# Attention probabilities stored as two 64-row rectangles, and the bias windows of rows 64 to 127 loaded without their first 64 columns

## The chip, the cores and the metric

The kernel runs on one core of a Trainium2 chip. The metric is the device time of one execution in microseconds (us). Three runs of the kernel before gave 3012.86, 2994.27 and 3012.19 us, a median of 3012.19 us; a fourth execution, the profiled one, took 3002.64 us.

## The reference, cut to what matters

The program computes one decoder layer for 8 sequences of 512 rows by 256 numbers: self attention with relative positions, cross attention over 1601 context rows, and a feed-forward part whose operands are rounded to four-bit blocks. Only the self attention matters here. It has 16 heads of 16 numbers, and the distance between key and query is clipped to 20 on both sides:

```python
idx = jnp.clip(pos[None, :] - pos[:, None], -MAX_REL, MAX_REL) + MAX_REL
rk2 = rel_k[idx]
rv2 = rel_v[idx]
attn1 = jnp.einsum('bhqd,bhkd->bhqk', q, k)
attn2 = jnp.einsum('bhqd,qkd->bhqk', q, rk2)
attn = jax.nn.softmax((attn1 + attn2) / scale, axis=-1)
w1 = jnp.einsum('bhqk,bhkd->bhqd', attn, v)
w2 = jnp.einsum('bhqk,qkd->bhqd', attn, rv2)
```

So for one query row only 40 key columns have a distance of their own (the band); left of them and right of them the relative term is constant.

## The kernel before

The eight sequences ("batches") are worked one after the other in a loop that is written for each of five engines, and the engines keep in step by semaphores. A batch's attention has four tiles `t` of 128 query rows, and a tile four groups `g` of `HG = 4` heads. The order of work on each engine is written out by hand; no scheduler changes it.

The band lies on a diagonal: row `p` of a tile needs columns `p` to `p + 39` of a window of `WIN = 168` columns. An engine can't shift each partition by another amount, so the kernel turns diagonals into columns by way of DRAM. It writes rows with one pitch and reads them back with another: the scratch tensors `bias_scr` and `prob_scr` are written or read with a pitch of `WIN = 168` on one side and `SKEW = 169` on the other.

For every group SP (the queue that issues these DMAs, in order) does the following in `attn_tile` (lines 685 to 701):

- `load_window` (lines 590 to 601) reads the biases for the group two ahead from `bias_scr` into `Wn`, 128 rows by 4 heads by 168 columns. It waits until VectorE has used the window that is overwritten and until the two writes to `bias_scr` have landed.
- `load_q` (line 578) fetches the next tile's queries, and `store_eb` (line 587) writes the next tile's bias right of the band, which GpSimd has made in `far_edge`. The last tile of a batch has neither.
- `store_probs` (lines 673 to 677) waits until ScalarE has written the group's four heads of probabilities into `P` and writes 128 rows by 4 heads by 168 columns to `prob_scr`.
- `load_band` (lines 679 to 683) waits until the store of the group before has landed (`p_stored`) and reads that group's band, 40 columns per row, into `Pband`.
- In the tiles 0 and 1, `store_band` (line 510) writes the band of biases for the tile two ahead, 128 rows by 16 heads by 40 columns.

`P` and `Wn` each hold two groups (by `g % 2`). ScalarE's `exps` (lines 1091 to 1103) writes a group's probabilities into `P` and has to wait until the store of the group two earlier has landed; VectorE's `bias` (lines 1375 to 1386) adds a window to the scores in PSUM and waits for `win_loaded`. The window's view `Wz` reaches over columns beside the 168 loaded ones, and these margins have to be zero. The space is used for other things in the rest of the batch, so GpSimd's `margins` (lines 808 to 811) sets them to zero once per batch, near the end of the batch before, around `finish(3)`, the last rounding step of the feed-forward part.

TensorE computes scores two groups ahead, transposes the probabilities and weighs the values. The rest of a batch (cross attention, feed-forward, the next batch's preparation) follows, and in it the keys are read back by three DMAs to 48, 48 and 32 partitions (line 661, by `LOADS_K`).

The lines to keep in mind:

```python
sp.dma_start(Wn[:, (g % 2) * HG:(g % 2 + 1) * HG, 0:WIN],
             bias_scr[t, g * HG:(g + 1) * HG, 0:128 * WIN]
             .rearrange("h (p r) -> p h r", r=WIN)).then_inc(win_loaded[g % 2], 16)
...
LOADS_K = ((0, 3), (3, 6), (6, 8))
...
sp.dma_start(Kp[lo * HD:hi * HD, :, :], k_scr[0:(hi - lo) * HD]).then_inc(k_loaded, 16)
```

Of the kernel before, what the change touches and what calls it, by code (L numbers as in the profile page):

```python
# [21 lines left out]
NB, S, E, H, HD = 8, 512, 256, 16, 16  # L22
T = S // 128
# [3 lines left out]
BAND = 2 * MAX_REL  # L27
# [39 lines left out]
WEIGH_AT = 2  # L67
EMPTY_AT = 3
DVE_EVAC = 1
STORES = 2 * PARTS + 16  # L70
# [20 lines left out]
def build(nc, bass, mybir, d, out):  # L91
# [5 lines left out]
    with ctx:  # L97
# [446 lines left out]
        def _(sp):  # L544
# [45 lines left out]
            def load_window(nb, t, g):  # L590
                m = (nb * T + t) * NG + g
                if t or g > 1:
                    sp.wait_ge(scores_biased, (m - 1) * HG + 1)
                    sp.sem_inc(waits_alone, 1)
                sp.wait_ge(eb_stored[g], 16 * (T * nb + t + 1) + 1)
                sp.sem_inc(waits_alone, 1)
                sp.wait_ge(bias_stored[t], 16 * (nb + 1) + 1)
                sp.sem_inc(waits_alone, 1)
                sp.dma_start(Wn[:, (g % 2) * HG:(g % 2 + 1) * HG, 0:WIN],  # L599
                             bias_scr[t, g * HG:(g + 1) * HG, 0:128 * WIN]  # L600
                             .rearrange("h (p r) -> p h r", r=WIN)).then_inc(win_loaded[g % 2], 16)

# [69 lines left out]
            def batch(b, final):  # L672
                def store_probs(t, g):
                    sp.wait_ge(probs_ready, (b * T + t) * H + (g + 1) * HG + 1)
                    sp.sem_inc(waits_alone, 1)
                    sp.dma_start(prob_scr[t, g * HG:(g + 1) * HG, 0:128 * WIN].rearrange("h (p r) -> p h r", r=WIN),
                                 P[:, (g % 2) * HG:(g % 2 + 1) * HG, t * 128:t * 128 + WIN]).then_inc(p_stored[g % 2], 16)

                def load_band(t, g):
                    sp.wait_ge(p_stored[g % 2], 16 * ((b * T + t) * 2 + g // 2 + 1) + 1)  # L680
                    sp.sem_inc(waits_alone, 1)
# [26 lines left out]
                sp.sem_inc(waits_alone, 1)  # L708
                sp.wait_ge(p_stored[1], 16 * T * 2 * (b + 1) + 1)
                sp.sem_inc(waits_alone, 1)  # L710
# [27 lines left out]
            for k in range(2):  # L738
                sp.wait_ge(win_loaded[k], 16 * T * 2 * NB + 1)
            for g in range(NG):  # L740
# [6 lines left out]
        def _(pool):  # L747
# [59 lines left out]

            def margins(g):
                if g == 0:
                    pool.memset(Wz[:, 0:NFAR], 0.0).then_inc(margins_zero, 1)  # L810
                pool.memset(Wn[:, g * HG:(g + 1) * HG, WIN:WP], 0.0).then_inc(margins_zero, 1)

            def pads(nb):
# [43 lines left out]
            pool.wait_ge(m_act, 4 + 1)  # L857
            margins(0)
            margins(1)
            pads(0)  # L860
            def batch(b, final):
# [93 lines left out]
                if not final:  # L955
                    pool.wait_ge(quant_v, NQ0 + (b + 1) * QPB + 1)
                    pool.sem_inc(waits_alone, 1)
                    margins(0)
                finish(3)
                if not final:  # L960
                    margins(1)
                    far_edge(b + 1, 0, 2)
# [15 lines left out]
        def _(act):  # L978
# [107 lines left out]
            def batch(b, final):  # L1086
# [4 lines left out]
                def exps(t, h):  # L1091
# [3 lines left out]
                    if j == 0 and (t or g > 1):  # L1095
                        act.wait_ge(transposed, (m - 1) * HG + 1)
                        act.wait_ge(mass_mul, m)
                        act.wait_ge(p_stored[g % 2], 16 * (tile * 2 + g // 2) + 1)
                    if t == 0 and h == 0:
# [144 lines left out]
        def _(dve):  # L1244
# [125 lines left out]
            def batch(b, final):  # L1370
# [4 lines left out]
                def bias(t, h):  # L1375
# [4 lines left out]
                    if j == 0:  # L1380
                        dve.wait_ge(win_loaded[g % 2], 16 * (tile * 2 + g // 2 + 1) + 1)
                    dve.wait_ge(scores_ready, u + 2)
# [27 lines left out]

                dve.wait_ge(margins_zero, 3 * (b + 1) + 1)
                dve.sem_inc(waits_alone, 1)
# [696 lines left out]
```

## Time and profile before

| what | us |
|---|---|
| three runs | 3012.86, 2994.27, 3012.19 |
| median of the three | 3012.19 |
| the profiled execution | 3002.64 |
| its span in the trace | 3000.8 |
| median of a store of probabilities, from issue to landing | 5.1 |

The profiled execution's time is 1.8 us longer than its span, which runs from the first to the last instruction. A batch takes some 359 us, of which the attention takes about 95. Names such as L676 are lines of the kernel printed above. PE is TensorE, DVE VectorE, ACT ScalarE and POOL GpSimd; SP is the engine that issues DMAs, and an SP row's duration is the time that the issuing instruction took, not the transfer. The DMA share is the busy share of the 16 DMA engines; it can pass 1 where an engine's packets overlap in the record.

### The profile page before, as it was taken

To read this page: it belongs to the slowest core of one execution; us is meant where nothing else is said; L and a number is where in the kernel's file an instruction comes from. 1 tells how busy PE (TensorE), PEld (TensorE's weight loads), DVE (VectorE), ACT (ScalarE), POOL (GpSimd) and SP (SyncE) were. 2 spreads that over 40 slices of the span, in tenths; PEclk is the share of its full clock that TensorE was granted. 3 is DMA by queue.
4 is the path that set the end of the run, shared out by engine and by line. 5 is a ranking of instruction groups with operands and counts; after the bars stand their busy time and mean duration, and the time that the engine had idled before them with its cause. 6 is when DMAs were issued, how large, how long until landed. Compare 5 with 4: busy or idle time off the path is not lost.

```text
span 3000.8 us, 49455 instructions
## 1 busy us (share of the span) xinstructions
PE 2558.5 (85%) x14884; PEld 1748.6 (58%) x14884; DVE 1702.6 (57%) x3890; ACT 1168.4 (39%) x2089; POOL 1218.4 (41%) x977
## 2 busy tenths in 40 slices
PE   3687899878998889978999789987899878997777
PEld 1365567555665556655566565665566555665545
DVE  5736644665446664566646665366644666456625
ACT  1236333462234622345333542336323462234511
POOL 2543344433544245342553425443344434434222
PEclk8799999998999989999999999999999999999989
DMA  8608200781018700295005930069100880029500
GB/s 243 135 10 199 59 1 14 169 189 30 1 36 180 185 1 1 78 178 145 1 8 104 195 95 1 8 141 199 53 1 18 174 192 17 1 69 181 127 1 7
DMA packets 471337, 258.35 MB, mean 86 GB/s; under 512 B 211870, under 2 KB 467126, under 8 KB 468022
## 3 DMA queue, kind: packets, MB, share of 16 engines
q1 hardware_dynamic: 437990, 249.32, 35.4%
q10 hardware_dynamic: 33024, 5.24, 1.7%
q8 instruction: 139, 2.28, 0.3%
q14 instruction: 184, 1.51, 0.2%
HBM read 129.15 MB, written 125.35 MB: 85 GB/s over the span
## 4 chain that ended last, share of the span: by engine, by line
PE 58%; DMA 11%; DVE 9%; issue 8%; SPq 7%; ACT 4%; POOL 3%; ACTq 0%; DVEq 0%; POOLq 0%
PE PS L1609 53%; DMA prob_scr<-arena 9%; PE PS L1612 5%; SPq L599 2%; SPq L587 1%; DVE arena L479 1%; ACT arena L1102 1%; SPq L578 1%; ACT arena L1109 1%; SPq L682 1%; DVE ss L1484 1%; POOL rstd L429 1%; SPq L510 1%; DVE arena L1313 1%; ACT arena L1158 1%
## 5 line engine op out<-in xcount | busy, mean ns | idle before, releaser
L1609 PE MATMUL PS<-arena 128*17 128x128 f32 (+7 forms) x6656 | 758.1, 315 | 153.7 <-ACT arena L1102 139.4
L1609 PEld LDWEIGHTS PS<-arena 128*17 128x17 f32 (+2 forms) x6656 | 502.2, 125 | 349.6 <-ACT arena L1102 156.8
L1612 PE MATMUL PS<-ident,arena 128*128 128x128 f32 (+1 forms) x3312 | 534.4, 291 | 102.4 <-DVE arena L1306 31.0
L1612 PEld LDWEIGHTS PS<-ident,arena 128*128 128x128 f32 (+1 forms) x3312 | 399.3, 148 | 280.5 <-issue 118.3
L1385 DVE CUSTOM_DVE_ANT_0 PS<-PS,arena 128x512 f32<-128x512 f32 x512 | 346.6, 708 | 237.3 <-DMA arena<-bias_scr 163.0
L1102 ACT ACTIVATE arena<-PS,nmax 128x512 f32<-128x512 f32 x512 | 344.5, 700 | 204.4 <-DMA prob_scr<-arena 169.0
L429 POOL TENSOR_TENSOR crn<-crn,mhalf 128x8 f32<-128x8 f32 (+1 forms) x208 | 373.2, 1800 | 116.7 <-DVE crn L1294 115.2
L1609 PE MATMUL PS<-cwk,arena 128*128 128x512 f32 (+1 forms) x832 | 410.3, 617 | 2.6 <-ACT arena L995 2.6
L990 ACT ACTIVATE arena<-PS 128x512 f32<-128x512 f32 (+1 forms) x208 | 124.1, 597 | 558.6 <-PE PS L1609 558.6
L876 POOL TENSOR_TENSOR arena<-arena,mass_mask 128x512 f32<-128x512 f32 x128 | 163.8, 1279 | 392.7 <-ACT arena L1102 357.1
L1109 ACT ACTIVATE arena<-PS 128x512 f32<-128x512 f32 x384 | 237.2, 619 | 10.4 <-PE PS L1609 9.2
L1609 PEld LDWEIGHTS PS<-cwk,arena 128*128 128x128 f32 (+1 forms) x832 | 160.1, 196 | 128.7 <-issue 115.4
L429 POOL TENSOR_TENSOR rn<-rn,mhalf 128x16 f32<-128x16 f32 x32 | 92.9, 2905 | 294.3 <-DVE rn L1486 294.3
L1292 DVE TENSOR_REDUCE css<-arena 128x8 f32<-128x512 f32 (+1 forms) x208 | 141.8, 682 | 86.2 <-ACT arena L1000 85.8
L1313 DVE TENSOR_TENSOR arena<-arena,crn 128x512 f32<-128x512 f32 (+1 forms) x208 | 142.7, 686 | 60.0 <-POOL crn L429 57.9
L775 POOL TENSOR_TENSOR arena<-tail_mask,arena 128x512 f32<-128x512 f32 x128 | 133.4, 1047 | 104.2 <-DMA bias_scr<-arena 87.8
L429 POOL TENSOR_TENSOR crs<-crs,mhalf 128x1 f32<-128x1 f32 (+1 forms) x104 | 63.9, 614 | 266.4 <-DVE crs L1285 266.4
L429 POOL TENSOR_TENSOR rstd<-rstd,mhalf 128x4 f32<-128x4 f32 (+1 forms) x48 | 44.6, 930 | 251.8 <-DVE rstd L442 168.2
L1609 PE MATMUL PS<-cwq,arena 128*128 128x512 f32 x256 | 121.7, 620 | 14.4 <-DVE arena L1479 7.2
L1000 ACT ACTIVATE arena<-arena 128x512 f32<-128x512 f32 (+1 forms) x208 | 131.1, 630 | 3.5
L1609 PE MATMUL PS<-wdT,arena 128*128 128x256 f32 (+1 forms) x384 | 99.1, 400 | 33.9 <-ACT arena L1201 24.1
L1609 PE MATMUL PS<-arena,w 128*128 128x512 f32 x256 | 118.2, 607 | 7.2 <-DVE arena L1527 7.2
(161 smaller groups left out, 3528.0 us busy)
## 6 DMA issues: line engine op xcount, KB each, us to landing
arena<-bias_scr SPq DMA_DIRECT2D x128, 336.0 KB, 4.4
prob_scr<-arena SPq DMA_DIRECT2D x128, 336.0 KB, 5.1
bias_scr<-arena SPq DMA_DIRECT2D x128, 256.0 KB, 5.6
q_scr<-arena SPq DMA_DIRECT2D x128, 128.0 KB
arena<-q_scr SPq DMA_DIRECT2D x128, 128.0 KB, 5.7
arena<-k_scr SPq DMA_DIRECT2D x16, 768.0 KB, 12.0
arena<-prob_scr SPq DMA_DIRECT2D x128, 80.0 KB, 4.0
arena<-far_scr SPq DMA_DIRECT2D x16, 546.0 KB, 7.9
```

What stands on the lines that cost most here:

```text
L429: pool.tensor_tensor(x, x, mhalf[0:x.shape[0], 0:x.shape[1]], ALU.pow).then_inc(done, 1)
L775: pool.tensor_tensor(Eb[:, eb_slot(t, g), :, :], tail_mask[:].unsqueeze(1).broadcast_to([128, HG, 128]), bcast(Rb[:, t, g * HG:(g + 1) * H ...
L876: pool.tensor_tensor(prod[:], P[:, (g % 2) * HG:(g % 2 + 1) * HG, t * 128 + BAND:t * 128 + BAND + 128], mass_mask[:].unsqueeze(1).broadcas ...
L990: act.activation(kns[0:n, j % 4, :], bank(6, parts=n), ACT.Copy).then_inc(kc_ready, 1)
L1000: act.activation(csq[0:crows(j % CT), j % 2, :], kns[0:crows(j % CT), j % 4, :], ACT.Square)\
L1102: act.activation(P[:, (g % 2) * HG + j, PAD:PAD + S], bank(j), ACT.Exp, bias=nmax[:, j:j + 1], scale=-1.0).then_inc(probs_ready, 1)
L1109: act.activation(PTs[:, pt_slot(t, h), :], bank(t_bank(t, h)), ACT.Copy).then_inc(pt_copied[0], 1)
L1292: st(dve.tensor_reduce(css[0:n, j % 2, :], csq[0:n, j % 2, :].rearrange("p (h c) -> p h c", c=XD), AX.X, ALU.add))
L1313: dve.tensor_tensor(k, k, bcast(crn[0:n, j % 2, :], XD), ALU.mult).then_inc(cs_ready, 1)
L1385: dve.tensor_tensor_reduce(out=bank(j), in0=bank(j), in1=Wz[:, at:at + S], scale=-0.25, scalar=BIG, op0=ALU.add, op1=ALU.min, accum_out=nm ...
L1609: return pe.matmul(o, l, r, start=start, stop=stop, **kw)
L1612: return pe.transpose(o, i, ident[0:i.shape[0], 0:i.shape[0]])
```

## The change

The store of probabilities becomes two DMAs. Rows 0 to 63 write columns 0 to 103 of the window, and rows 64 to 127 write columns 64 to 167. The 40 columns of each row's band lie within these. The load of a bias window becomes two DMAs as well: rows 0 to 63 load all 168 columns, rows 64 to 127 only columns 64 to 167. The 64 columns beside these are set to zero by GpSimd in `margins`, once per batch for each of the two halves of `Wn`, with a wait on either side. The semaphore counts that belong to these DMAs double.

```diff
+HP = 64
+HWIN = HP + BAND
...
-                sp.dma_start(Wn[:, (g % 2) * HG:(g % 2 + 1) * HG, 0:WIN],
-                             bias_scr[t, g * HG:(g + 1) * HG, 0:128 * WIN]
-                             .rearrange("h (p r) -> p h r", r=WIN)).then_inc(win_loaded[g % 2], 16)
+                rows_of = bias_scr[t, g * HG:(g + 1) * HG, 0:128 * WIN].rearrange("h (p r) -> p h r", r=WIN)
+                for lo, c in ((0, 0), (HP, HP)):
+                    sp.dma_start(Wn[lo:lo + HP, (g % 2) * HG:(g % 2 + 1) * HG, c:WIN], rows_of[lo:lo + HP, :, c:WIN])\
+                        .then_inc(win_loaded[g % 2], 16)
...
-                    sp.dma_start(prob_scr[t, g * HG:(g + 1) * HG, 0:128 * WIN].rearrange("h (p r) -> p h r", r=WIN),
-                                 P[:, (g % 2) * HG:(g % 2 + 1) * HG, t * 128:t * 128 + WIN]).then_inc(p_stored[g % 2], 16)
+                    rows_of = prob_scr[t, g * HG:(g + 1) * HG, 0:128 * WIN].rearrange("h (p r) -> p h r", r=WIN)
+                    for lo in (0, HP):
+                        sp.dma_start(rows_of[lo:lo + HP, :, lo:lo + HWIN],
+                                     P[lo:lo + HP, (g % 2) * HG:(g % 2 + 1) * HG, t * 128 + lo:t * 128 + lo + HWIN])\
+                            .then_inc(p_stored[g % 2], 16)
...
-                    sp.wait_ge(p_stored[g % 2], 16 * ((b * T + t) * 2 + g // 2 + 1) + 1)
+                    sp.wait_ge(p_stored[g % 2], 32 * ((b * T + t) * 2 + g // 2 + 1) + 1)
...
-            def margins(g):
+            def margins(nb, g):
                 if g == 0:
                     pool.memset(Wz[:, 0:NFAR], 0.0).then_inc(margins_zero, 1)
                 pool.memset(Wn[:, g * HG:(g + 1) * HG, WIN:WP], 0.0).then_inc(margins_zero, 1)
+                pool.wait_ge(margins_zero, 5 * nb + (2 if g == 0 else 4) + 1)
+                pool.sem_inc(waits_alone, 1)
+                pool.memset(Wn[HP:128, g * HG:(g + 1) * HG, 0:HP], 0.0).then_inc(margins_zero, 1)
+                pool.wait_ge(margins_zero, 5 * nb + (3 if g == 0 else 5) + 1)
+                pool.sem_inc(waits_alone, 1)
```

The same DMAs on SP for one group in the middle of a batch, from a bias window's load to the band's load, as the program stands before (the names are destination<-source, then partitions by heads by columns; the rows called ISA and REGISTER_ALU set up waits and addresses):

```order
L599 DMA arena<-bias_scr 128x4x168
L692 REGISTER_ALU
L578 DMA arena<-q_scr 128x4x128
L585 REGISTER_ALU
L587 DMA bias_scr<-arena 128x4x128
L676 DMA prob_scr<-arena 128x4x168
L682 DMA arena<-prob_scr 128x4x40
```

and as it stands after the change, where line numbers have moved by up to eleven:

```order
L603 DMA arena<-bias_scr 64x4x168
L603 DMA arena<-bias_scr 64x4x104
L698 REGISTER_ALU
L580 DMA arena<-q_scr 128x4x128
L587 REGISTER_ALU
L589 DMA bias_scr<-arena 128x4x128
L681 DMA prob_scr<-arena 64x4x104 x2
L688 DMA arena<-prob_scr 128x4x40
```

Five DMAs have become seven, in the same order; nothing has moved past anything else.

GpSimd at the end of a batch, around the last rounding step `finish(3)` (its row is the one that reads `qsc`), before:

```order
L956 ISA
L810 MEMSET arena 128x364
L811 MEMSET arena 128x4x364
L484 REGISTER_ALU
L486 TENSOR_TENSOR arena<-arena,qsc 128x704
L811 MEMSET arena 128x4x364
L775 TENSOR_TENSOR arena<-tail_mask,arena 128x512 x2
```

and after:

```order
L967 ISA
L816 MEMSET arena 128x364
L817 MEMSET arena 128x4x364
L818 ISA
L820 MEMSET arena 64x4x64
L821 REGISTER_ALU
L486 REGISTER_ALU
L488 TENSOR_TENSOR arena<-arena,qsc 128x704
L817 MEMSET arena 128x4x364
L818 REGISTER_ALU
L820 MEMSET arena 64x4x64
L821 REGISTER_ALU
```

A short memset with its waits stands ahead of the rounding step, and a second one behind it.

## Rows read from the trace of the kernel before

**Rows 1.** The page, part 4: the chain that ended last, by engine and by line.

```profile
PE 58%; DMA 11%; DVE 9%; issue 8%; SPq 7%; ACT 4%; POOL 3%; ACTq 0%; DVEq 0%; POOLq 0%
```

**Rows 2.** Stretches of one batch: the part after the attention, then the next attention.

```profile
core 0: us, PE busy (x) PEld busy (x) DVE busy (x) ACT busy (x) POOL busy (x), PEclk, DMA share, GB/s
690.00:945.00 255.00, 234.00 (x897) 157.18 (x896) 139.22 (x294) 78.77 (x139) 117.08 (x91) 0.96 0.19 42
945.00:1040.00 95.00, 74.95 (x896) 51.36 (x896) 62.70 (x164) 66.28 (x121) 32.81 (x28) 0.96 0.85 189
```

**Rows 3.** The waits: who waited for whom, us in total, times, longest us.

```profile
ACT arena L1102 <- DMA prob_scr<-arena: 169.0, 80, 6.2
...
DVE PS L1385 <- DMA arena<-bias_scr: 163.0, 64, 8.0
```

**Rows 4.** The chain in order of time, 970 to 1040: start us, us, what.

```profile
968.24 5.74 DMA prob_scr<-arena
...
976.74 4.43 DMA prob_scr<-arena
...
993.64 5.70 DMA prob_scr<-arena
```

**Rows 5.** The chain, 1028 to 1040, by line: the end of a batch's last tile.

```profile
by line: PE PS L1609 24.8%; PE PS L1612 24.3%; ACT arena L1109 22.3%; issue 16.0%; ACT arena L1102 10.2%; DVE arena L1425 2.3%; ACTq L1101 0.9%; ACTq L1108 0.6%; DVE arena L1424 0.5%; ACTq L1096 0.3%; ACTq L1097 0.3%
```

**Rows 6.** SP's instructions in order of time, one tile: start us, us, engine, line.

```profile
974.76 0.36 SPq L599 DMA_DIRECT2D arena<-bias_scr  x1
...
976.74 0.44 SPq L676 DMA_DIRECT2D prob_scr<-arena  x1
...
983.92 2.32 SPq L599 DMA_DIRECT2D arena<-bias_scr  x1
...
987.20 1.80 SPq L587 DMA_DIRECT2D bias_scr<-arena  x1
...
989.67 1.61 SPq L682 DMA_DIRECT2D arena<-prob_scr  x1
```

**Rows 7.** Line 676, the store of probabilities: from issue to landing.

```profile
DMA to landing us min/median/max: 2.6/5.1/9.2
```

**Rows 8.** The page, part 6: DMA issues, count, KB each, us to landing.

```profile
arena<-bias_scr SPq DMA_DIRECT2D x128, 336.0 KB, 4.4
prob_scr<-arena SPq DMA_DIRECT2D x128, 336.0 KB, 5.1
```

**Rows 9.** DMA queue q1, 672.5 to 673.5: one store of probabilities and nothing else.

```profile
q1 hardware_dynamic: 445, 0.30, 98.0%
```

**Rows 10.** DMA queue q1, 2733.5 to 2734.5: writes of 512 B (line 587).

```profile
q1 hardware_dynamic: 681, 0.34, 116.9%
```

**Rows 11.** DMA queue q1, 1651 to 1652: loads of 256 B (line 578).

```profile
q1 hardware_dynamic: 854, 0.21, 127.7%
```

**Rows 12.** Four stretches, columns as in rows 2: DMA share and GB/s stand last.

```profile
34.00:44.00 10.00, 2.30 (x8) 1.24 (x7) 7.34 (x16) 2.72 (x4) 2.38 (x2) 0.81 1.02 422
923.50:931.50 8.00, 5.94 (x30) 4.41 (x31) 4.56 (x8) 1.83 (x6) 4.89 (x4) 1.00 0.99 191
986.00:990.50 4.50, 2.43 (x45) 1.77 (x34) 1.99 (x6) 1.63 (x4) 1.22 (x2) 1.00 0.81 75
989.00:998.00 9.00, 6.60 (x71) 4.30 (x72) 4.73 (x13) 6.72 (x13) 2.32 (x2) 1.00 1.03 241
```

**Rows 13.** GpSimd in order of time, end of a batch: start us, us, what.

```profile
572.19 0.40 POOL L810 MEMSET arena<- 128x364 f32 x1
572.52 1.31 POOL L811 MEMSET arena<- 128x1456 f32 x1
574.10 1.39 POOL L486 TENSOR_TENSOR arena<-arena,qsc 128x704 f32<-128x704 f32 x1 [0.27 <-DVE arena L481]
...
578.69 0.23 POOL L816 MEMSET arena<- 128x160 f32 x1
```

**Rows 14.** TensorE in order of time, end of the same batch.

```profile
577.35 0.88 PE L1612 MATMUL PS<-ident,arena 128*128 128x128 f32 x6
```

More of the change, by code:

```diff
@@ L708, in batch @@
                 sp.sem_inc(waits_alone, 1)
-                sp.wait_ge(p_stored[1], 16 * T * 2 * (b + 1) + 1)
+                sp.wait_ge(p_stored[1], 32 * T * 2 * (b + 1) + 1)
                 sp.sem_inc(waits_alone, 1)
@@ L738, in _ @@
             for k in range(2):
-                sp.wait_ge(win_loaded[k], 16 * T * 2 * NB + 1)
+                sp.wait_ge(win_loaded[k], 32 * T * 2 * NB + 1)
             for g in range(NG):
@@ L857, in _ @@
             pool.wait_ge(m_act, 4 + 1)
-            margins(0)
-            margins(1)
+            margins(0, 0)
+            margins(0, 1)
             pads(0)
@@ L957, in batch @@
                     pool.sem_inc(waits_alone, 1)
-                    margins(0)
+                    margins(b + 1, 0)
                 finish(3)
                 if not final:
-                    margins(1)
+                    margins(b + 1, 1)
                     far_edge(b + 1, 0, 2)
@@ L1097, in exps @@
                         act.wait_ge(mass_mul, m)
-                        act.wait_ge(p_stored[g % 2], 16 * (tile * 2 + g // 2) + 1)
+                        act.wait_ge(p_stored[g % 2], 32 * (tile * 2 + g // 2) + 1)
                     if t == 0 and h == 0:
@@ L1380, in bias @@
                     if j == 0:
-                        dve.wait_ge(win_loaded[g % 2], 16 * (tile * 2 + g // 2 + 1) + 1)
+                        dve.wait_ge(win_loaded[g % 2], 32 * (tile * 2 + g // 2 + 1) + 1)
                     dve.wait_ge(scores_ready, u + 2)
@@ L1409, in attn_dve @@
                             edge_sum(t, h // HG)
-                dve.wait_ge(margins_zero, 3 * (b + 1) + 1)
+                dve.wait_ge(margins_zero, 5 * (b + 1) + 1)
                 dve.sem_inc(waits_alone, 1)
```

## The prediction, made before the change was run

> **What bounds the kernel now.** I read the chain that ended last first. TensorE holds 58% of it, but DMA transfers hold 11% and the issuing of DMAs on SP 7% [rows 1]; the reader is to see that a part of the time is not computing. Next come the stretches of one batch. In the 255 us after an attention TensorE is busy for 234 and the DMA engines for 0.19 of the time; in the 95 us of an attention TensorE is busy for only 75 and the DMA engines for 0.85, at 189 GB/s [rows 2]. So the change, which lies wholly in the attention apart from two memsets, acts on the one stage where the DMA engines are the busiest unit. The waits name what stalls: ScalarE's exponentials wait 169.0 us in total for stores of probabilities, in 80 places, and VectorE's biases wait 163.0 us for windows [rows 3]. The chain in order of time shows how: a tile's last store (5.74 us), then, 2.76 us after it landed, the next tile's first store (4.43 us), and so on [rows 4]. In the last tile of a batch this stops: there the chain runs through TensorE and ScalarE alone [rows 5], since no queries and no next biases are moved. So three of four tiles are bound by DMA: 3 tiles x 4 groups x 8 batches = 96 of 128 groups.
>
> Within such a tile SP's own rows tell a second thing. An issue takes 0.36 us where nothing holds it, but later in the tile 2.32, 1.80 and 1.61 us [rows 6]: the transfers ahead have not drained, and SP stands. A store lands after 2.6 us at best and 5.1 us in the median [rows 7]; what lies between the two is queueing behind other transfers. Less work in the queue should thus shorten the tile almost one to one.
>
> **The change part by part: what the queue has to move.** A store moves 336 KB in runs of 672 B [rows 8], that is 512 packets, 32 for each of 16 engines. Alone in the queue, 445 such packets took 98.0% of 16 engines for 1 us [rows 9]: 0.98 x 16 / 445 = 35.2 ns each. Packets of 512 B took 1.169 x 16 / 681 = 27.5 ns [rows 10] and of 256 B 1.277 x 16 / 854 = 23.9 ns [rows 11]. A packet of 416 B (104 columns) lies between the last two: 23.9 + 160/256 x 3.6 = 26.2 ns, 9.0 ns less than now. The store still has 512 packets, so it saves 32 x 9.0 ns = 0.29 us; the window's load has 16 of its 32 packets per engine shortened and saves 0.14 us. Together that is 0.43 us per group, and 96 x 0.43 = 41 us for the kernel.
>
> **Half the partitions at a time.** Each new DMA touches only 64 of 128 partitions, and there is a row that speaks against that. While the 128-partition weights are loaded, the DMA engines move 422 GB/s at a share of 1.02; while the keys are read back to 48, 48 and 32 partitions (line 661), they move 191 GB/s at a share of 0.99 [rows 12]. The engines are as busy and move less than half. If every half transfer ran at 191 GB/s, a store half of 64 x 4 x 416 B = 106.5 KB would take 0.56 us and both 1.12, against 32 x 35.2 ns = 1.13 us before: nothing saved. The window's halves (172.0 and 106.5 KB) would take 0.90 + 0.56 = 1.46 us against 1.13: 0.33 us lost. The sum would be +0.32 us per group. The Trainium skill, SBUF — State Buffer, section "Door 1: The DMA port swizzle", has the reason: partitions 0 to 63 reach only 8 of 16 ports, and it gives about 218 GB/s for them. The trace agrees in kind, with 191 against 422 GB/s; by the skill's figure the two stores would save 0.15 us and the two loads lose as much, so the sum would be about zero.
>
> So the two ends are -0.43 and +0.32 us per group. I take -0.18, two thirds of the way to the first. That end rests on a row of this very store, with its size, tensor and queue; the other rests on long loads that stay on the same partitions for microseconds, while here a half lasts half a microsecond, the other half follows at once, and transfers over all partitions stand between. For 96 groups that is -17 us.
>
> **SP's two extra issues.** Each group issues seven DMAs instead of five, at 0.36 to 0.44 us each [rows 6], some 0.8 us more with the gaps. Behind the added window issue on SP stand the queries, the next biases and the store, for which ScalarE waits. Later in a tile this is covered: the three held issues shown alone stand 2.32 + 1.80 + 1.61 - 3 x 0.36 = 4.65 us for the queue, more than eight extra issues of 0.44 (3.5 us). The uncovered place is the first store of a tile, where all issues take 0.36 to 0.44 us. But that store lands after 4.43 us [rows 4] against 2.6 for a free one, so up to 1.8 us of transfers ahead hide it. Bounds: 0 to 0.8 us in 32 tiles, 0 to 26 us. I take 0.2 us per tile, near the covered end, for 6 us.
>
> **GpSimd's memsets.** A memset of 160 columns takes 0.23 us and of 364 columns 0.40 us [rows 13], so one of 256 about 0.31 us; the half number of partitions changes nothing that the rows show. Ahead of `finish(3)` GpSimd now waits, sets and waits again, so `finish(3)` starts perhaps 0.2 to 0.5 us later than 574.10; 0.27 us before that are idle anyway. It ends at 575.49 now, and TensorE's transposes of its result start at 577.35 [rows 13, 14], being busy until then: 1.86 us of cover. The second memset delays work for the next attention by as little. Cost nothing; without that cover, 0.5 us in 7 batches, 4 us.
>
> **Sum.** -17 + 6 + 0 = -11 us against the profiled execution's 3002.6 us (span 3000.8 plus 1.8 around it): 2992 us. That execution is 0.3% below the median of the three runs, 3012.2 us; a measurement of this kernel tells about 1% (30 us) from no change.
>
> **The rivals.** First, the bytes count in full: no loss by half partitions, issues covered, and the last tiles' transfers count too. Then 128 x 0.43 = 55 us go, 2948 us. For it: a DMA share of 0.85 over the stage [rows 2] and issues that stand for the queue [rows 6]. Against it: the 191 GB/s.
>
> Second, and on the other side: short writes to DRAM clog the queue. Line 510 writes 2048 runs of 160 B in the tiles 0 and 1. Right behind one of these the engines were held for 0.81 of 4.5 us and moved 75 GB/s, and just after that 241 GB/s [rows 12]: 4.5 x (1 - 75/241) = 3.1 us lost for 2048 writes, 1.5 ns each. If a 416 B write does the same, 512 of them add 0.78 us to each store, and a group costs 0.78 - 0.18 = 0.60 us more: 96 x 0.60 + 6 = 64 us, 3066 us. It decides from the run length at which a write is short, somewhere between 160 and 512 B, since writes of 512 B ran at 0.34 MB in 1 us [rows 10]. The Trainium skill, DMA: Bandwidth & Descriptors, section "Specifications", states such a point: at least 512 B for full rate, below it read-modify-write. The 160 B rows agree with it; no run here shows 416 B. Against it: the 160 B packets come four times as densely.
>
> Third, half partitions cost what the key loads show: 96 x 0.32 + 6 to 26 us, 3039 to 3060 us. For it stands one row, against it the short halves.
>
> Fourth, the change could do less than it says, if the stores that are on the chain were late through waits and not through bytes. Then the time stays at 3000, inside the forecast's own range.
>
> **How the numbers follow.** The forecast, within 30 us of no change, has its own range of 2972 to 3025 us and a chance of 0.42; it takes in the fourth rival. The full gain has 0.28, short writes 0.17, half partitions 0.13. So faster by over 1%: 0.28; within 1%: 0.42; slower by over 1%: 0.30. The range that leaves out 2 in 10 reaches from just under the full gain to just under the short writes' price: 2945 to 3060 us.
>
> **What would show it.** The page should show 25 MB less: 128 x 128 KB of stores and 128 x 64 KB of windows. The store alone in the queue at a batch's end should show packets near 26 ns; 35 ns or more there, at 416 B, would be short writes or shared ports. The attention's DMA share should fall a little from 0.85. The issues held for 1 us and more should get fewer in a tile's second half, and the first store of a tile should land no later than now. `finish(3)` may start later, but the transposes behind it should not move. The prediction is wrong if the attention of a batch takes over 1 us less or more per tile than now, if a stretch at a low rate follows each store as it follows line 510, or if the extra issues on SP show up in the chain ahead of a store.

## The result and the profile after

The changed kernel takes 3024.01 us in the median of 27 runs (3011.12 to 3033.19); the kernel before takes 3004.25 us in the median of 27 runs beside it. The ratio is 1.0063 with a 95% interval of 1.005 to 1.0075: slower by 0.6%, some 19 us. The forecast was 2992 us, a gain of 11 us. The time lies inside its range and within 1% of no change, but on the other side of it.

The bytes went as predicted. The page counts 233.21 MB, 25.1 MB less than before, and the pieces of its part 6 are smaller and land sooner, each from its own issue ([rows 8] for before):

```profile
prob_scr<-arena SPq DMA_DIRECT2D x256, 104.0 KB, 3.2
...
arena<-bias_scr SPq DMA_DIRECT2D x128, 168.0 KB, 3.2
...
arena<-bias_scr SPq DMA_DIRECT2D x128, 104.0 KB, 3.4
```

Yet the time did not follow. The chain that ended last, by engine and by line (part 4 of the page), shows what holds the time instead. After the change; for the kernel before, [rows 1] has the engines:

```profile
PE 51%; SPq 17%; DMA 9%; issue 8%; DVE 8%; ACT 3%; POOL 3%; DVEq 0%; ACTq 0%; POOLq 0%
PE PS L1620 47%; SPq L603 5%; PE PS L1623 4%; SPq L580 4%; SPq L681 3%; DMA prob_scr<-arena 3%; DMA bias_scr<-arena 2%; DMA q_scr<-arena 2%; SPq L589 1%; DMA arena<-bias_scr 1%; SPq L688 1%; DVE arena L1324 1%; DVE ss L1495 1%; SPq L634 1%; POOL rstd L431 1%
```

Before, by line:

```profile
PE PS L1609 53%; DMA prob_scr<-arena 9%; PE PS L1612 5%; SPq L599 2%; SPq L587 1%; DVE arena L479 1%; ACT arena L1102 1%; SPq L578 1%; ACT arena L1109 1%; SPq L682 1%; DVE ss L1484 1%; POOL rstd L429 1%; SPq L510 1%; DVE arena L1313 1%; ACT arena L1158 1%
```

The reader is to see SP's queue: its issues held 7% of the chain before and hold 17% now, while transfers fell from 11 to 9% and TensorE from 58 to 51%. The issues of the windows, the queries and the stores (lines 603, 580 and 681) hold 5, 4 and 3%; before, those of the windows and the queries (599 and 578) held 2 and 1%. The transfers of the stores fell from 9 to 3%. Such a share shows where the chain runs and is no price: one of the experiments below has SP at 14% and no change in time. The view of one line gives the issue time (minimum, median and longest, ns), for the store of before and for the halves of after:

```profile
L676 SPq DMA_DIRECT2D prob_scr<-arena x128: 359/441/2168, 230.2 to 2820.5; - x128
```

```profile
L681 SPq DMA_DIRECT2D prob_scr<-arena x256: 580/610/2020, 231.4 to 2830.1; - x128
```

A half of 64 rows holds SP longer than a whole of 128 rows did, even at best: 0.58 us against 0.36. Two of them and the gap between them take 1.27 us. SP's instructions in order of time show what that makes of a group (start us, us, engine, line; x2 is a pair):

```profile
1001.98 1.26 SPq L603 DMA_DIRECT2D arena<-bias_scr  x2
1003.42 0.47 SPq L580 DMA_DIRECT2D arena<-q_scr  x1
1004.11 0.36 SPq L589 DMA_DIRECT2D bias_scr<-arena  x1
1004.59 1.27 SPq L681 DMA_DIRECT2D prob_scr<-arena  x2
1006.22 1.25 SPq L603 DMA_DIRECT2D arena<-bias_scr  x2
1007.65 0.46 SPq L580 DMA_DIRECT2D arena<-q_scr  x1
1008.30 0.37 SPq L589 DMA_DIRECT2D bias_scr<-arena  x1
1008.78 1.27 SPq L681 DMA_DIRECT2D prob_scr<-arena  x2
1010.29 0.41 SPq L688 DMA_DIRECT2D arena<-prob_scr  x1
```

Nothing is held here and SP does not wait; the gaps of 0.1 to 0.4 us are short instructions that set up the next issue. Window pair to window pair is 4.24 us at the start of a tile. The chain in order of time runs through these very issues, piece after piece, without a wait for anything else:

```profile
997.89 3.29 DMA prob_scr<-arena
...
1001.26 0.36 SPq L688
...
1001.98 0.60 SPq L603
...
1002.63 0.61 SPq L603
...
1003.42 0.47 SPq L580
...
1004.11 0.36 SPq L589
...
1004.59 0.60 SPq L681
...
1005.24 0.62 SPq L681
```

In the kernel before the same place of a tile was bridged by a store's 4.43 us of transfer [rows 4]. SP's own waits say it from the other side (who waited for whom, us in total, times, longest). Before, the band load stood waiting for stores to land:

```profile
SPq L681 <- DMA prob_scr<-arena: 138.3, 80, 5.1
```

After, the same wait is at line 687 and is a good third of it. SP comes later to it, and the stores land sooner; no run separates the two:

```profile
SPq L687 <- DMA prob_scr<-arena: 53.0, 32, 2.9
```

The compute engines wait less for the DMAs named, but not less in all. Part 5 of the page gives all idle time before the biases and the exponentials (after the second bar), and how much of it the DMA ended. Before, then after:

```profile
L1385 DVE CUSTOM_DVE_ANT_0 PS<-PS,arena 128x512 f32<-128x512 f32 x512 | 346.6, 708 | 237.3 <-DMA arena<-bias_scr 163.0
L1102 ACT ACTIVATE arena<-PS,nmax 128x512 f32<-128x512 f32 x512 | 344.5, 700 | 204.4 <-DMA prob_scr<-arena 169.0
```

```profile
L1396 DVE CUSTOM_DVE_ANT_0 PS<-PS,arena 128x512 f32<-128x512 f32 x512 | 346.5, 710 | 250.4 <-DMA arena<-bias_scr 149.7
L1113 ACT ACTIVATE arena<-PS,nmax 128x512 f32<-128x512 f32 x512 | 343.2, 697 | 202.0 <-DMA prob_scr<-arena 133.3
```

The stretch of one attention, columns as in [rows 2] but 100 us long instead of 95, shows that the queue is no longer what fills:

```profile
945.00:1045.00 100.00, 77.48 (x904) 57.01 (x904) 63.56 (x164) 67.28 (x121) 32.72 (x28) 0.90 0.78 155
```

The DMA share is 0.78 instead of 0.85 and the rate 155 instead of 189 GB/s. The granted clock in it is 0.90 instead of 0.96, between the two levels of 1.2 and 2.4 GHz. In this pair of traces that is not where the time went: over the whole run the clock is 0.942 against 0.948, and TensorE's busy time did not grow (2557.4 us against 2558.5). Over many runs the clock does fall with the slower kernels. On the chip that ran the changed kernel once more (below) the mean is 0.940 for the kernel before and 0.936 for the changed one, and between runs of one kernel there 0.001 of it goes with some 2 us. By that estimate a third of the 22 us between the two means goes with the clock; which of the two draws the other is not shown.

Where does the longer time sit? Two issues of each trace show the start of an attention, the window's load just ahead of the first store and that store. Before, then after:

```profile
589.36 0.37 SPq L599 DMA_DIRECT2D arena<-bias_scr  x1
...
590.97 0.44 SPq L676 DMA_DIRECT2D prob_scr<-arena  x1
```

```profile
589.28 1.26 SPq L603 DMA_DIRECT2D arena<-bias_scr  x2
...
591.88 1.28 SPq L681 DMA_DIRECT2D prob_scr<-arena  x2
```

From one to the other takes 1.61 us before and 2.60 after, and it is so in all eight attentions (1.59 to 1.69 before, 2.55 to 2.61 after): the issues in between put the first store off by 1.0 us. From an attention's first store to its last, the eight together take 664.3 us before and 667.2 after, so there the bytes saved and the issues added nearly cancel. The two make 8 x 1.0 + 2.9 = 10.9 us, as much as the spans of the two traces differ by. Other stretches differ by several us as well and cancel, and the profiled execution after took 3013.45 us, 10.6 less than the median, so the agreement is in part luck.

### The profile page after: what moved, and what is told of

Same layout as the page of the kernel before. It is cut to its first block, busy times and chain, and to the rows that moved or that the text cites. A ratio compares the mean times of both kernels' runs of the same rounds, so it can differ in the third digit from the quotient of the medians.

```text
span 3011.7 us, 49787 instructions
## 1 busy us (share of the span) xinstructions
PE 2557.4 (85%) x14884; PEld 1757.2 (58%) x14884; DVE 1705.7 (57%) x3890; ACT 1172.2 (39%) x2089; POOL 1223.7 (41%) x993
## 2 busy tenths in 40 slices
DMA packets 475435, 233.21 MB, mean 77 GB/s; under 512 B 314271, under 2 KB 471223, under 8 KB 472119
## 4 chain that ended last, share of the span: by engine, by line
PE 51%; SPq 17%; DMA 9%; issue 8%; DVE 8%; ACT 3%; POOL 3%; DVEq 0%; ACTq 0%; POOLq 0%
PE PS L1620 47%; SPq L603 5%; PE PS L1623 4%; SPq L580 4%; SPq L681 3%; DMA prob_scr<-arena 3%; DMA bias_scr<-arena 2%; DMA q_scr<-arena 2%; SPq L589 1%; DMA arena<-bias_scr 1%; SPq L688 1%; DVE arena L1324 1%; DVE ss L1495 1%; SPq L634 1%; POOL rstd L431 1%
## 5 line engine op out<-in xcount | busy, mean ns | idle before, releaser
L1623 PEld LDWEIGHTS PS<-ident,arena 128*128 128x128 f32 (+1 forms) x3312 | 407.5, 150 | 277.0 <-issue 123.0
L1120 ACT ACTIVATE arena<-PS 128x512 f32<-128x512 f32 x384 | 234.3, 611 | 26.2 <-PE PS L1620 24.8
```

Source lines behind the costliest of these rows:

```text
L1120: act.activation(PTs[:, pt_slot(t, h), :], bank(t_bank(t, h)), ACT.Copy).then_inc(pt_copied[0], 1)
L1623: return pe.transpose(o, i, ident[0:i.shape[0], 0:i.shape[0]])
```

## The experiments

Three theories: the issues cost (SP, which issues in order, is held 0.6 us by each half); the ports cost (a half reaches only half of the partitions); short writes cost (416 B to DRAM). The kernel before took 2988 to 3040 us on the chips used, so only ratios against it on the same chip are compared.

**The change in parts.** First the store's halves alone, then the window's halves with the memsets alone. The code in this section is shortened: a `...` within a line stands for the heads of the group.

```diff
 # e1: store as in the change, window load as before
+for lo in (0, HP):
+    sp.dma_start(rows_of[lo:lo + HP, :, lo:lo + HWIN], P[lo:lo + HP, ...])
 # e2: window load as in the change, store as before
+for lo, c in ((0, 0), (HP, HP)):
+    sp.dma_start(Wn[lo:lo + HP, ..., c:WIN], rows_of[lo:lo + HP, :, c:WIN])
```

> Only the store of probabilities is cut into two halves of 64 rows by 104 columns; the window's load stays whole and GpSimd gets no memset. Theory of the issues (each 64-row DMA holds SP for 0.60 us against 0.36, and SP works in order): SP gets 2 x 0.60 - 0.36 = 0.84 us more per group, about half of what the whole change adds, against 0.29 us saved in the queue; 1.000 to 1.005 of before, and two rows of about 0.60 us for the store's line. Theory of the ports (half the partitions halve the rate): the store alone saves nothing and loses nothing, 0.998 to 1.002, with issues still at 0.36 us in a free queue. Theory of short writes (416 B writes clog): all of the loss or more comes from this half, 1.006 or more, and stores that land later than before.

> Only the window's load is cut into two halves (168 and 104 columns), with GpSimd's memsets; the store stays whole at 128 rows by 168 columns. Issues: 0.84 us more on SP per group against 0.14 us saved in the queue, so somewhat worse than the store alone: 1.002 to 1.008. Ports: this is where the loss sits (0.33 us per group more in the queue): 1.006 to 1.012, with windows that land later than before's 4.4 us. Short writes: no loss, 0.997 to 1.001.

Measured: the store alone 0.9901 [0.9863, 0.9939], the load alone 1.0051 [1.0026, 1.0076]. The two halves of the change have opposite signs, which no theory had foreseen for the first. The changed kernel was run once more on another chip to see whether the two add:

> The changed kernel itself once more, to stand beside the parts on one chip. If the two halves of the change simply add, the store's part (0.990) and the load's part (1.005) give 0.993 to 0.998. If SP's time per group is what costs, the two parts do not add, because each alone leaves SP some slack and both together do not: 1.003 to 1.010, as measured first (1.0063). Ports theory: the load part costs the same with and without the store part, so 0.993 to 0.999.

Measured 1.007 [1.0043, 1.0097]. They do not add: the parts give 0.995. The theory of the issues had expected that.

**Bytes without issues.** One DMA each, over all 128 rows, of 104 columns (the store's is shown). This kernel leaves out a part of the computation: rows 0 to 63 get zeros for the first 64 columns of their window, rows 64 to 127 lack a part of their stored band, and the band is read back at a pitch of 168.

```diff
-sp.dma_start(prob_scr[...].rearrange("h (p r) -> p h r", r=WIN), P[..., t * 128:t * 128 + WIN])
+sp.dma_start(prob_scr[...].rearrange("h (p r) -> p h r", r=WIN)[:, :, 0:HWIN], P[..., t * 128:t * 128 + HWIN])
```

> What fewer bytes alone bring: one DMA of 128 rows by 104 columns for the store and one for the window's load, five issues per group as before. It leaves out part of the computation: the rows 0 to 63 get zeros for the first 64 columns of their bias window, the rows 64 to 127 lack part of their stored band, and the band is read back at a pitch of 168. Issues: 2 x 0.29 us less per group in the queue at no cost on SP, 0.975 to 0.990 of before. Ports: the same. Short writes: each store costs 0.78 us more, 1.000 to 1.02, with stores that land later than 5.1 us in the median.

Measured 0.9774 [0.9736, 0.9812]. 33.6 MB less (224.79 against 258.35) brought 2.26%, 0.067% per MB. Short writes are out as a cause of the loss: 128 x 512 writes of 416 B are in this kernel, and it is faster than the kernel before. So the loss of 64 us that the second rival priced by the 160 B writes did not come. While one store of this kernel and nothing else moved, from 668.9 to 669.4, the queue shows

```profile
q1 hardware_dynamic: 325, 0.14, 98.5%
```

that is 0.985 x 16 x 500 / 325 = 24.2 ns for a packet of 416 B, 17 B per ns, against 35.2 ns and 19 B per ns at 672 B [rows 9]. The Trainium skill, DMA: Bandwidth & Descriptors, section "Specifications", wants 512 B for full rate; the trace agrees in kind, with a rate lower by a tenth.

**Issues without bytes.** The kernel before, with tiny DMAs of 64 rows on SP into a tile that nothing reads: both places, behind the window load only, behind the store only. Each moves 2 KB by its page, not the 4 of the first expectation, and what that calls "ahead of the window load" stands behind it.

```diff
+sp.dma_start(spare[:, k, :, :], d["tail_mask"][0:64, :].rearrange("p (a c) -> p a c", a=4)[:, :, 0:2])
```

> The kernel before with two DMAs of 64 rows and 8 bytes a run more per group on SP, one ahead of the window load and one behind the store of probabilities, into a tile that nothing reads; they move 4 KB each. Issue theory: each holds SP for 0.55 to 0.65 us, and the time grows by what the two extra issues of the change cost, 1.010 to 1.030. Ports theory: they carry no bytes worth the name, 0.998 to 1.005.

> The kernel before with only the one tiny DMA of 64 rows per group that stands behind the window load, ahead of the query load, the bias store and the store of probabilities. Issue theory by place: most of what both tiny DMAs cost (1.011), 1.005 to 1.011. Ports theory of the load (its halves cost because each fills only half of the partitions): a DMA without bytes costs little in this place, 0.998 to 1.004.

> The kernel before with only the tiny DMA of 64 rows per group that stands behind the store of probabilities, ahead of the band load and of the next group's window load. Issue theory by place: 0.999 to 1.005. If an issue costs the same wherever it stands: 1.004 to 1.007, half of the 1.011 of both.

Measured: both 1.011 [1.0081, 1.0138], behind the load 1.0061 [1.004, 1.0082], behind the store 1.0036 [1.0019, 1.0053]. The line of the tiny DMA in the kernel with both:

```profile
L589 SPq DMA_DIRECT2D spare<-in_tail_mask x256: 539/540/3023, 230.4 to 2890.1; - x128
```

So a DMA of this shape holds SP 0.54 us with hardly a byte to move, and 256 of them cost 1.1%. That is more than the net loss of 0.6 to 0.7%, though less than what the halves cost with all their bytes (below). It is not the price of the issue alone. Each tiny DMA still has 256 runs, so that the page counts 540970 packets instead of 471337, and SP waits for the one before it to land (11.2 us in total with both, 16.8 and 17.6 us with one). Whether the place matters stays open: the intervals of the two places overlap.

**Halves without fewer bytes.** All 168 columns, in upper and lower half, or in even and odd rows, each of which reaches over all 128 partitions; and two DMAs split by heads, 128 rows each.

```diff
 # e3 (both transfers), e11 and e16 (load), e12 (store): lo in (0, 64)
+sp.dma_start(Wn[lo:lo + HP, ..., 0:WIN], rows_of[lo:lo + HP, :, 0:WIN])
 # e9 (both), e15 and e17 (load): lo in (0, 1)
+sp.dma_start(Wn[lo:128:2, ..., 0:WIN], rows_of[lo:128:2, :, 0:WIN])
 # e4 (both): j in (0, 2)
+sp.dma_start(Wn[:, (g % 2) * HG + j:(g % 2) * HG + j + 2, 0:WIN], rows_of[:, j:j + 2, :])
```

> Both transfers in two halves of 64 rows, but of all 168 columns, so that no byte is saved; no extra memsets. The narrow transfers alone brought 2.26% for 33.5 MB, and the whole change cost 0.6%, so the halves cost some 2.9%: issue theory 1.018 to 1.035; ports theory the same range, since the rows are halved in the same way. Near 1.00 would say that neither the issues nor the ports cost anything and that the loss sits in the column cut or in the memsets.

> As the halves of all 168 columns, but one DMA takes the even rows and the other the odd rows, so that each still has 64 rows and each reaches all parts of the 128 partitions. Issue theory: SP is held 0.60 us by each of them as well and the time is that of the upper and lower halves, 1.018 to 1.035. Ports theory: the cost goes, 0.995 to 1.006.

> Both DMAs are cut in two by heads and not by rows: 128 rows by 2 heads by 168 columns each. No bytes are saved, and each DMA touches all partitions. If it is the number of issues alone, each at 0.36 us: SP gets 0.72 us more per group, 1.001 to 1.005. If it is the issue of half the rows that is dear, the rows of the two lines stay at 0.36 to 0.44 us in a free queue and the time stays within 0.998 to 1.004, less than the whole change though no byte is saved. Ports: no loss, 0.998 to 1.002. If any cut makes an issue take 0.60 us: 1.008 or more, as no bytes are saved.

Measured: upper and lower 1.0162 [1.0137, 1.0188], even and odd 1.0129 [1.0102, 1.0156], by heads 0.9992 [0.997, 1.0014]. Even rows do not take the cost away, so most of it is not the half of the partitions: their DMAs hold SP 0.61 us as well. By heads there are as many DMAs and as many bytes, over all partitions too, and they land alike (medians of 3.4 and 3.8 us, with even and odd rows 3.7 and 3.5). What differs most is the issue, 0.46 us in the median instead of 0.61: from a window's load to an attention's first store it is 2.1 us by heads, 2.6 by rows and 1.6 whole (medians of eight). That is the best evidence that the issue is what costs, though the two ran on different chips. It is not the issue time alone either, since by heads SP is held longer than before, has 14% of the chain, and nothing is lost. From part 6 of the page by heads, against 4.4 and 5.1 us for the whole transfers [rows 8]:

```profile
arena<-bias_scr SPq DMA_DIRECT2D x256, 168.0 KB, 3.4
prob_scr<-arena SPq DMA_DIRECT2D x256, 168.0 KB, 3.8
```

Counted from the first issue that is 3.4 + 0.46 = 3.9 and 4.3 us, 0.5 and 0.8 us sooner than in the kernel before. In the other kernels that leave them whole the medians are 4.0 to 4.8 us for the load and 4.3 to 5.1 for the store, so only the load's parts are clearly sooner. That this pays for SP's added time is argued, not shown.

**Where the halves cost.** Load alone and store alone, all columns:

> The window load alone in two halves of 64 rows, all 168 columns, no byte saved, no extra memsets; the store stays one DMA. Issue theory by time alone: half of what both halves cost (1.0162), 1.005 to 1.011. Issue theory by place (the load stands at the head of a group on SP, ahead of the query load, the bias store and the store of probabilities): nearly all of it, 1.009 to 1.015, which is the load part of the change (1.0051) and the 8.4 MB it saves at 2.05 us each. If only both together cost something: below 1.004.

> The store of probabilities alone in two halves of 64 rows, all 168 columns, no byte saved; the window load stays one DMA. Issue theory by time alone: 1.005 to 1.011. Issue theory by place: little, 0.998 to 1.004, since the store part of the change gave 0.9901 and the 16.8 MB it saves are worth 1.1%. If only both together cost something: below 1.004.

Measured: load 1.0109 [1.0078, 1.014], store 1.0014 [0.9992, 1.0037]. So nearly all of the cost comes with the load. The landing does not tell why. Part 6 of the two pages, the load's first, then the store's:

```profile
arena<-bias_scr SPq DMA_DIRECT2D x256, 168.0 KB, 4.1
```

```profile
prob_scr<-arena SPq DMA_DIRECT2D x256, 168.0 KB, 4.1
```

From the first issue on, 0.61 + 4.1 = 4.7 us for both, within what whole transfers take in these kernels. The place on SP does differ: queries, next biases and the store stand behind the load's halves. From a window's load to an attention's first store it is 2.6 us with the load in halves and 1.6 with the store in halves (medians of eight). That this makes the whole difference is argued; the tiny DMAs did not settle it. With the price per MB the parts of the change come out as the expectations had worked out: store 1.0014 less 16.8 MB x 0.067% = 0.990 (measured 0.9901), load 1.0109 less 8.4 MB x 0.067% = 1.005 (measured 1.0051). The latter has no term for the memsets, and needs none within its interval.

**Issue or ports, for the load.** Even and odd rows for the load alone, then both forms on one chip:

> The window load alone in two DMAs, even rows and odd rows, all 168 columns; the store stays one DMA. Issue theory: what the upper and lower halves cost (1.0109), 1.007 to 1.013, since SP is held as long. Ports theory of the load: the cost goes, 0.997 to 1.004.

> The window load in an upper and a lower half of 64 rows, all 168 columns, once more, to stand beside the even and odd rows on one chip: 1.008 to 1.014 under either theory, as before (1.0109).

> The window load in even and odd rows, all 168 columns, once more. Issue theory alone: the same as the upper and lower halves beside it, within 0.002. Issue and partitions together: 0.003 to 0.007 below them, at 1.003 to 1.008, which is also what the tiny DMA in this place cost (1.0061).

Measured: even and odd rows 1.0052 [1.003, 1.0074] and again 1.0052 [1.0029, 1.0076]; upper and lower halves 1.0091 [1.0064, 1.0118]. Both hold SP 0.61 us, but they land differently (from issue to landing, us, upper and lower first):

```profile
L603 SPq DMA_DIRECT2D arena<-bias_scr x256: 574/609/2508, 221.3 to 2816.1; - x128
...
DMA to landing us min/median/max: 2.8/3.9/7.4
```

```profile
L603 SPq DMA_DIRECT2D arena<-bias_scr x256: 580/610/2334, 223.2 to 2810.6; - x128
...
DMA to landing us min/median/max: 2.6/3.4/7.3
```

The truth lies between the two theories. The added issue on the load costs about 0.5% by the even rows, and the tiny DMA in this place cost as much within its interval. Halves of the partitions cost some 0.3 to 0.6% more and land 0.5 us later. The sign is the same in three pairs. In the two pairs on one chip the intervals overlap a little, but run against run the upper and lower halves are slower in 50 of 55 and, with both transfers, in 41 of 42 comparisons. So the sign is shown, and the size is not settled. The rule of the Trainium skill, SBUF — State Buffer, section "Door 1: The DMA port swizzle", by which even rows reach all 16 ports and rows 0 to 63 only 8, agrees in kind.

**SP's standstill.** At a tile's end SP waits for the last store to land before it loads its band, ahead of the next tile's issues. Here that band load is moved behind the next tile's first store, in the changed kernel, with the store part alone, and in the kernel before.

```diff
 if g:
     load_band(t, g - 1)
+elif t:
+    load_band(t - 1, NG - 1)
...
-load_band(t, NG - 1)
+if last:
+    load_band(t, NG - 1)
```

> The changed kernel, with the band load of a tile's last group issued after the first store of the next tile, so that SP does not stand at the end of a tile until that tile's last store has landed. Issue theory: SP is what the groups wait for, and its standstill at three tile ends of every batch (about 1.5 us each, 24 of them) goes: 0.990 to 1.003 against the kernel before, where the changed kernel has 1.007. If SP were not the bound: 1.005 to 1.009.

> The store part of the change alone (two halves of 104 columns), with the same late band load. Issue theory: SP has slack here within a group, so the late load brings less: 0.978 to 0.992, where the store part alone has 0.9901. If the standstill hides behind other waits: 0.988 to 0.993.

> The kernel before with the band load of a tile's last group issued after the next tile's first store, nothing else. If the late load helps only where SP is overloaded, as in the changed kernel (1.007 to 0.9955): 0.994 to 1.001. If the standstill at a tile's end costs about as much whatever the number of issues: 0.986 to 0.994.

Measured: after 0.9955 [0.9932, 0.9979], store part 0.9838 [0.9807, 0.9868], before 0.9847 [0.9822, 0.9872]. The first was within what the issue theory expected, but it does not speak for it: the kernel before gains 1.5%, the changed kernel 1.1% (from 1.007) and the store part 0.6% (from 0.9901). So the standstill does not cost more where there are more issues. It costs least, with the chips different, in the kernel that writes less without splitting its load. SP's wait for stores in the kernel before with the late band:

```profile
SPq L681 <- DMA prob_scr<-arena: 33.6, 51, 2.0
```

It was 138.3 us. And its chain, where SP has fallen from 7% [rows 1] to 4%:

```profile
PE 60%; DVE 10%; issue 8%; DMA 8%; ACT 6%; SPq 4%; POOL 3%; ACTq 0%; DVEq 0%; POOLq 0%
```

Both the late band alone and the late band with the narrow store beat the kernel before, by 1.5 and 1.6%, and the changed kernel by more. Between these two nothing can be told: they ran on different chips and their intervals overlap.

## Why the prediction was wrong, point by point

**The bound.** It read three of four tiles as bound by DMA, with SP standing because transfers had not drained. The waits and the chain of the kernel before bear that out in part. One band load moved, with not a byte less, was worth 1.5%, so a part of the standing was the order of SP's work and not the length of the queue. The reading also missed that SP's time is the next limit close behind: in the new trace two groups run through SP's issues alone.

**The queue, -17 us.** The number came out, and by luck. It is 41 us for the bytes less 24 us (96 x 0.25) for the half partitions. On one chip the narrow halves stand at 1.0070 and the same halves with all columns at 1.0162: 25.1 MB, with the memsets' cost if they have one, bring 0.92%, some 28 us and not 41. Half partitions, as the difference of upper and lower halves from even and odd rows (1.0162 and 1.0129), cost some 10 us and not 24. That makes -18 us. Where no issue was added the bytes would be worth 25.1 x 0.067% = 1.7%, 50 us, near the 41. That the rest is lost because SP sets the pace is argued from the chain. The packets are as estimated or a little slower: while a store's narrow halves moved at a batch's end, from 677.4 to 677.9,

```profile
q1 hardware_dynamic: 206, 0.08, 77.1%
```

that is 0.771 x 16 x 500 / 206 = 29.9 ns each, between the 26.2 of the estimate and the 35.2 of before [rows 9], with the engines a quarter idle. A narrow store over all rows took 24.2 ns with the engines 98.5% busy (above), so both come with the halves. Which part is SP, which gives the second half 0.6 us after the first, and which the half of the partitions, is not shown.

**SP's two extra issues, +6 us: this is the step that failed.** It priced them at 0.36 to 0.44 us, some 0.8 us a group with the gaps, by issues of the same lines, and held them covered by 4.65 us of standing. But the cut changes the shape of the DMA, and the trace of before did hold rows with dearer shapes, such as the stores of the query parts, whose issue takes 0.57 us at best:

```profile
L631 SPq DMA_DIRECT2D q_scr<-arena x128: 570/575/1861, 77.3 to 2697.6; - x128
```

Bounds from both sides by the nearest rows should have reached there. Measured, a half takes 0.61 us; a group gets 2 x 1.27 us for 0.36 + 0.44, so 1.7 us more and not 0.8. At the first store of an attention, which the step had named as the uncovered place, 1.0 us of it shows in every batch, where up to 0.8 had been allowed. Nor was the standing a cover: even and odd rows, with no byte saved and all partitions reached, cost 1.29%, some 39 us, where the bound reached to 26 and the value taken was 6. In the prediction's terms the sum is then -28 for the bytes, +10 for the half partitions and +39 for the issues, +21 us instead of -11. The first two misses cancel; the third, 33 us, is the whole error. Each term is uncertain by some 8 us or more, and that they add up to the 1.0070 of that chip is by construction; the runs of the result gave +19.

**Half the partitions.** The value taken, two thirds of the way to "no loss", charged a third of 0.47 us per group to the load, 15 us, and of 0.28 us to the store, 9 us. For the load 0.3 to 0.6% go with the half partitions, 9 to 17 us, about as charged. No run separates them from the issue for the store, but halves of it cost next to nothing in all (1.0014).

**The memsets, 0.** Right in the duration, and in the cover of the transposes. GpSimd in order of time, at the same place as [rows 13]:

```profile
573.78 0.31 POOL L820 MEMSET arena<- 64x256 f32 x1 [0.15 <-POOL arena L817]
574.42 1.39 POOL L488 TENSOR_TENSOR arena<-arena,qsc 128x704 f32<-128x704 f32 x1 [0.34 <-POOL arena L820]
```

A memset takes 0.31 us as estimated. Against the memset of line 816 just before, `finish(3)` starts 2.44 us later instead of 1.91, 0.53 us more where 0.2 to 0.5 were expected. The transposes behind it begin at 577.14 instead of 577.35 [rows 14], 5.16 us behind that memset in both traces: not later.

```profile
577.14 0.87 PE L1623 MATMUL PS<-ident,arena 128*128 128x128 f32 x6
```

The second memset is less small than "as little": GpSimd's work for the next attention starts 1.2 us later (5.73 us behind the memset of line 816 instead of 4.50). VectorE's first bias comes 12.5 us behind that memset instead of 12.3, in the mean of the seven batches that have it, some 2 us for the kernel, which the window's halves may cost as well. No run has the narrow halves without the memsets, so a small cost over all batches is not excluded.

**The rivals.** Short writes fell with the narrow kernel. The full gain is near what the bytes are worth without the issues (67 us for 33.6 MB, 50 by the same price for 25.1). Half partitions are a true part of the loss, shown for the load. The mechanism that decided was none of the four but a term of the sum, and its sign stood among the things that would show the prediction wrong: extra issues on SP in the chain ahead of a store.

## What to carry to other kernels

Splitting a DMA to save bytes buys bytes with issue time: multiply the new issues by the issue time of a DMA of that very shape before counting the bytes. Where an engine that issues in order stands waiting for a full queue, do not count that standing as cover for more issues: it was no cover in the halves with all columns (1.0129 even where all partitions are reached), and a change that empties the queue takes it away. Look first at what the issuing engine waits for: one band load moved behind the next store was worth 1.5%, where the bytes of this change brought 0.9% with its issues in place.

## What the runs showed of the hardware that was not expected

Half of a DMA can hold SP longer than the whole: 64 rows of 4 runs take 0.61 us, 128 rows of 4 runs 0.36 to 0.46. Best cases are 0.57 to 0.58 against 0.36 us. The bytes hardly matter (0.54 us for the 2 KB of a tiny DMA), nor does it matter which rows (even and odd: 0.61 us). The number of rows alone does not set it either: line 570 of the kernel before, whose DMA has 65 rows of one run each, takes 0.36 us in the median:

```profile
L570 SPq DMA_DIRECT2D arena<-in_ctx x8: 348/355/485, 102.9 to 2475.2; - x8
```

Nor does the number of runs alone: 128 rows of 2 runs (by heads) take 0.36 us at best and 0.46 in the median. What in the shape sets it stays open. The two DMAs by heads land sooner together than one whole load (3.9 us from the first issue against 4.0 to 4.8). And writes of 416 B to DRAM, at 24.2 ns each, lost only a tenth of the rate per byte of 672 B writes.
